# A graph and transformer layer on one core: histogram of the edges, the norms, the node table and the edge-pair products put at other places

## The chip, the cores and the metric

The kernel runs on one core of a Trainium2 chip. Five engines have a queue each: PE (matrix products; its weight loads are shown as PEld), DVE (vector), ACT (scalar functions), POOL (here constants, gathers and scatters) and SP (here loads and stores). They meet through semaphores. The metric is the device time of one execution in microseconds.

## The reference

x has 3125 nodes of 256 values, and there are 50,000 edges (src, dst), sorted by dst.

```
xn = layernorm(x)
gnn: h = xn @ W; deg = edges per dst + 1; dinv = rsqrt(deg)
     out[dst] += dinv[src] * dinv[dst] * h[src], self loops too; leaky_relu(out + b)
mix: 4 layers: x = x + linear_attn(layernorm(x)); x = x + gelu(layernorm(x) @ W1 + b1) @ W2 + b2
     (k: softmax over all nodes; q: softmax over each head)
x = x + gnn(xn) + mix(xn)
x = x + mixture_of_experts(layernorm(x))      (8 experts, top 1, limited capacity)
```

The first layer of mix takes a layernorm of xn, which is a layernorm already: both norms have the mean of x, and their factors depend on its variance alone.

## The kernel before, in words

The nodes are 25 tiles (t) of 125 rows, in five groups (g) of five tiles. A product of full accuracy is three products of 16-bit halves (`three`, L1503), so most operands exist as a high part, which ACT writes, and a low part, which DVE writes.

**The start.** SP loads the destinations and x in five groups. DVE (L1190 to L1233) turns the destinations into floats, takes `bn_stats` of each tile and the moments of all (`norm_all`, L1175), computes 1/sqrt in 12 small steps (`newton`, L888), and scales x in place (L1201). It then works on the edges: window bases, which edges miss their window, and the hash of dst into a quotient (EHI) and a remainder (EDN, EDT). It runs `norm_all` again on the scaled x, and splits the key and value weights with ACT (`kv_split`). POOL writes constants until `const_done` (L563).

**The histogram of dst** gives the degrees. A block (`block`) takes 20 columns of 128 edges: one-hot rows of the remainder, 125 wide, and of the quotient, 25 wide. PE multiplies them, 20 products into one bank (L1763). DVE writes the quotient rows in one instruction (L1238) and 11 of 20 remainder rows, one instruction each, with a 32-bit scalar (L1241). ACT writes the other nine as relu(1 - d*d): nine squares and a relu (L759, L762). There are 20 blocks and two buffers. They stand in a loop over g with z1 (the norm of layer 0), its transposes (`z1_t`, `z1_hi`, `z1_low`) and the key maxima (`km`):

```
            with pe.Fori(0, G) as g:
                for c in range(HQ):
                    for j in Z1_AT[c]:
                        z1_t(g, g * TG, j)
                    block(g * HQ + c, c % 2)
```

**The node table.** After the last block DVE takes the degrees' roots, scales x by them into ZN and ZN2 (L1272), ACT copies the high part (L780), DVE writes the low part (L1276), POOL stores each group to `node_table` (L575), and PE transposes the scaled tiles into AGG, the sums of the graph part (L1783, ACT L784). PE then makes the bias products of layer 0 (`biases`), and the loop over four layers starts.

**A layer** is `head` (the key row), `kv` and `context` for 25 tiles, `mid` (attention matrices, first queries), and five bodies, one per group. In the `kv` part of every layer ACT takes the exponential (L701) and the high part of v (L703), and DVE the low parts (L1010 to L1014); in the first 13 tiles (PEEL) both split the weights too (`split`). Of layer 0 nothing of `kv` stands ahead of the table.

**A body** has 16 units (first half: W1 and gelu, with the transposes and key maxima for the next layer and the queries of the next group beside them), the attention of the next group, and five steps y (second half: W2 for one tile, 25 products). The graph's edges go along: each body handles ten pairs of edge columns. POOL gathers the rows of a pair from the table into one of five slots (L598) and fetches pair q+5 once pair q is multiplied. DVE writes the one-hots of a body in one instruction of 16-bit pairs (L1161). PE multiplies pairs 0 to 9 in steps y by `P_AT` (three in the first, then 2, 2, 2, 1; L1749), and DVE adds each two pairs to AGG (`collect`, L1173), one per step y.

After the layers follow the graph part's product, the routing, and the experts.

## Time and profile before

| | us |
|---|---|
| median of 3 runs | 1864.52 (1864.16 to 1869.74) |
| the profiled execution, own time | 1865.38 |
| its span, first to last instruction | 1863.6 |
| busy: PE / DVE / ACT / POOL | 1475.4 / 1286.2 / 779.5 / 685.1 |
| mean granted clock of PE, share of full | 0.927 |

The span is what the views cut into stretches; the execution's own time is 1.8 us more. Busy times are sums over stages in which different engines are full.

### The profile page before, as it was taken

The page shows a single profiled execution, that of the slowest core. Times are in us where ns is not written, and L with a number is a line of the kernel's source. Part 1 is how long each engine was busy: PE and PEld are TensorE (multiplying, and loading weights), DVE is VectorE, ACT ScalarE, POOL GpSimd, SP SyncE. Part 2 cuts the span into 40 slices and gives each one's busy share as a digit, 9 for nine tenths or more (in the row PEclk, how much of TensorE's full clock was granted, in tenths as well). Part 3 has the DMA queues.
Part 4 walks back from the last instruction along what each step waited for, and adds up shares of the span by engine and source line. Part 5 has one row for each costly group of instructions (what it writes and reads, how often), then busy time and mean ns, then how long its engine had stood idle before and what let it go on. Part 6 is the DMA issues. An engine that isn't in the chain of part 4 may idle for free.

```text
span 1863.6 us, 37085 instructions
## 1 busy us (share of the span) xinstructions
PE 1475.4 (79%) x11825; PEld 1177.9 (63%) x11825; DVE 1286.2 (69%) x3979; ACT 779.5 (42%) x1723; POOL 685.1 (37%) x817
## 2 busy tenths in 40 slices
PE   0566979998778899986889999788999756439996
PEld 0454567777646777774667777456887536417774
DVE  7775677887566788856688885668776365516775
ACT  0775324444332444433244443324444301227663
POOL 2002303444600144462014446201555430357887
PEclk9999989999988999998899999889999976569998
DMA  4002501111301011121101112200222423054531
GB/s 123 1 0 80 171 4 38 55 53 55 95 20 43 21 55 54 55 74 54 46 13 56 53 55 74 60 1 12 64 62 63 81 53 116 24 159 128 148 109 28
DMA packets 70801, 114.45 MB, mean 61 GB/s; under 512 B 20235, under 2 KB 50819, under 8 KB 70648
## 3 DMA queue, kind: packets, MB, share of 16 engines
q0 software_dynamic: 33936, 68.55, 13.4%
q1 hardware_dynamic: 36712, 43.97, 8.0%
q8 instruction: 84, 1.38, 0.3%
q14 instruction: 69, 0.57, 0.1%
HBM read 97.25 MB, written 17.78 MB: 62 GB/s over the span
## 4 chain that ended last, share of the span: by engine, by line
PE 42%; DVE 18%; issue 18%; POOL 9%; ACT 8%; DMA 2%; DVEq 1%; SPq 0%; POOLq 0%; ACTq 0%
PE PA L1503 19%; PE PH L1503 8%; POOL GB L598 7%; ACT HFB L737 2%; PE PC L1749 2%; PE PC L1602 2%; PE PA L1864 1%; DVE HLB L1456 1%; PE PH L1763 1%; POOL dispatched L628 1%; PE PC L1731 1%; DVE QR L1054 1%; ACT HHB L734 1%; DVE ZN L919 1%; DMA GB<-node_table,IB 1%
## 5 line engine op out<-in xcount | busy, mean ns | idle before, releaser
L598 POOL DMA_INDIRECT GB<-node_table,IB x400 | 397.3, 993 | 96.1 <-issue 91.1
L1503 PE MATMUL PH<-Z2B,W1H 128*128 128x250 f16 (+2 forms) x1536 | 342.8, 311 | 38.1 <-DVE Z2B L1085 18.5
L596 POOL TENSOR_TENSOR PPAD<-PPAD 128x1 f32<-128x1 f32 x200 | 42.5, 212 | 741.7 <-PE PC L1749 726.7
L1503 PE MATMUL PA<-W2H,HHB 128*125 128x256 f16 (+1 forms) x928 | 253.4, 273 | 1.0
L1503 PE MATMUL PA<-W2H,HLB 128*125 128x256 f16 (+1 forms) x928 | 252.9, 273 | 0.0
L1503 PE MATMUL PA<-W2L,HHB 128*125 128x256 f16 (+1 forms) x928 | 252.9, 273 | 0.0
L1503 PE MATMUL PH<-Z2B,W1L 128*128 128x375 f16 (+2 forms) x768 | 238.2, 310 | 0.0
L1503 PEld LDWEIGHTS PH<-Z2B,W1H 128*128 128x128 f16 x1536 | 136.2, 98 | 138.9 <-ACT HFB L737 51.9
L723 ACT ACTIVATE Z2B<-PT 128x250 f16<-128x250 f32 x100 | 34.3, 379 | 406.7 <-PE PT L1660 406.6
L734 ACT ACTIVATE HHB<-PH,B1C 128x375 f16<-128x375 f32 (+1 forms) x320 | 170.2, 532 | 50.8 <-PE PH L1503 47.4
L1094 DVE TENSOR_TENSOR HLB<-HFB,HHB 128x375 f16<-128x375 f32 (+1 forms) x320 | 150.3, 479 | 29.3 <-ACT HFB L737 28.6
L737 ACT ACTIVATE HFB<-PH,B1C 128x375 f32<-128x375 f32 (+1 forms) x320 | 169.0, 528 | 0.0
L1503 PE MATMUL PA<-KVH,ZB 128*125 128x512 f16 x400 | 140.1, 392 | 1.3 <-issue 1.2
L1503 PEld LDWEIGHTS PA<-W2H,HHB 128*125 128x125 f16 (+1 forms) x928 | 126.6, 136 | 3.9 <-DVE HLB L1456 2.5
L1503 PEld LDWEIGHTS PA<-W2L,HHB 128*125 128x125 f16 (+1 forms) x928 | 126.5, 136 | 0.3
L1503 PEld LDWEIGHTS PA<-W2H,HLB 128*125 128x125 f16 (+1 forms) x928 | 126.5, 136 | 0.0
L1100 DVE SCALAR_TENSOR_TENSOR X<-PA,X 125x256 f32<-125x256 f32 (+1 forms) x100 | 42.1, 421 | 118.3 <-PE PA L1503 117.3
L1573 PE MATMUL PT<-ID,ZN 125*128 125x125 f32 x200 | 46.8, 341 | 84.6 <-DVE ZN L1248 44.6
L1749 PE MATMUL PC<-OH,GB 128*128 128x96 f16 x1600 | 86.9, 206 | 16.7 <-DMA GB<-node_table,IB 16.6
L1503 PEld LDWEIGHTS PH<-Z2B,W1L 128*128 128x128 f16 x768 | 74.9, 98 | 37.9 <-issue 1.1
L1573 PEld LDWEIGHTS PT<-ID,ZN 125*128 125x128 f32 x200 | 29.1, 174 | 100.5 <-DVE ZN L1248 44.7
L1749 PEld LDWEIGHTS PC<-OH,GB 128*128 128x128 f16 x1600 | 79.2, 98 | 20.6 <-DMA GB<-node_table,IB 13.7
(301 smaller groups left out, 3590.6 us busy)
## 6 DMA issues: line engine op xcount, KB each, us to landing
AB<-in_L_ffn_w SPq DMA_DIRECT2D x8, 1024.0 KB, 8.5
ZB<-in_L_ffn_w SPq DMA_DIRECT2D x8, 1024.0 KB, 7.7
GB<-node_table,IB POOLq DMA_INDIRECT x400, 2.8
SW<-in_L_mix_W SPq DMA_DIRECT2D x4, 1024.0 KB, 8.1
HHB<-in_L_mix_W SPq DMA_DIRECT2D x4, 1024.0 KB, 6.1
dispatched<-OH POOLq DMA_DIRECT2D x16, 249.9 KB
QTB<-dispatched SPq DMA_DIRECT2D x8, 451.5 KB
X<-in_x SPq DMA_DIRECT2D x5, 560.0 KB
```

The source lines that it names most:

```text
L596: pool.tensor_tensor(PPAD[:, 2 + q:3 + q], PPAD[:, 0:1], PPAD[:, 1:2], ALU.add)
L598: pool.indirect_dma_start(out=GB[:, s, i, :], out_offset=None, in_=TAB, in_offset=bass.IndirectOffsetOnAxis(ap=IB[:, 2 * q + i:2 * q + i + ...
L628: pool.indirect_dma_start(out=BUF, out_offset=bass.IndirectOffsetOnAxis(ap=SIX[:, t:t + 1], axis=0), in_=ROWI[:, t, :], in_offset=None, bo ...
L723: act.activation(Z2H[:, :, j * P:(j + 1) * P], halves(PT[j % 2][:, 0:2 * P]), ACT.Copy).then_inc(t2_hi, 1)
L734: act.activation(HH[:, f, t0 * P:(t0 + tn) * P], PH[u % 2][:, 0:tn * P], ACT.Gelu, scale=1.0 / WS, bias=B1C[:, f:f + 1]).then_inc(hh_done, 1)
L737: act.activation(HF[:, u % RING, 0:tn * P], PH[u % 2][:, 0:tn * P], ACT.Gelu, scale=1.0 / WS, bias=B1C[:, f:f + 1]).then_inc(gelu_done, 1)
L1094: dve.tensor_tensor(HL[:, f, cols], HF[:, u % RING, 0:tn * P], HH[:, f, cols], ALU.subtract).then_inc(hl_done, 1)
L1100: dve.scalar_tensor_tensor(tile(g, j), PA[(j + 1) % 2][0:P, 0:D], 1.0 / WS, tile(g, j), ALU.mult, ALU.add).then_inc(x2_done, 1)
L1503: ins = pe.matmul(o, st(a, c), mv(b, c), start=(start and n == 0), stop=(stop and n == 3 * k - 1), **kw)
L1573: ins = pe.transpose(PT[j % 2][:, h * P:(h + 1) * P], ZN[:, j, h * 128:(h + 1) * 128], ID[0:P, 0:P])
L1602: ins = pe.matmul(PC[h][:, 0:129], EXP[x][:, b, h * 128:(h + 1) * 128], VX[y][:, b, h, 0:129], start=False, stop=False, skip_group_check=True)
L1749: ins = pe.matmul(PC[q // 2 % 2][:, h * W:(h + 1) * W], GB[:, s, i, c:c + 128], OH[:, 2 * q + i, :], start=(h + q % 2 + i + part == 0), st ...
```

## The change

- The hash of dst moves ahead of everything on DVE. The remainder and the quotient are stored as two equal 16-bit values side by side (EDT2, EHI2), and DVE writes 13 remainder rows, 126 wide, in one instruction and the quotient rows, 26 wide, in a second, both on 16-bit pairs. ACT writes seven rows. There are three buffers. Five of the 20 blocks run while x loads, 15 beside z1, three per group, in straight code.
- One set of statistics serves both norms: `newton` runs on 50 columns, var + eps and var(1 + eps) + eps*eps. z1 is made from the raw x. x is scaled in place later, by `normal`.
- The bias products of layer 0 stand behind the blocks of group 1.
- The key-value part of layer 0 is straight code of its own. In it DVE takes the degrees' roots (after tile 1), scales x (`normal`, two tiles behind), writes the low part of the table (`table_low`, three behind), and does the work on edge windows in tiles 13 to 19. ACT writes the high part (`table`) and copies the own term (`own`, five behind), which PE makes from the table's 16-bit parts. POOL stores chunks of four tiles. The layer loop now holds a layer's `mid` and bodies and then the next layer's keys.
- In a body pairs 0 to 4 go behind units 6, 8, 10, 12 and 14, with two of the collects; pairs 5 to 9 stay in the steps y, one each, with collects in steps 0, 2 and 4. The bias products of the next layer move from units 5 and 6 to 3 and 4.
- SP's load of W2 for layer 0 waits for the degrees instead of the table.

```diff
-    Z1_AT = ((0, 1), (2, 3), (4,), ())
+    Z1_AT = ((0, 1), (2, 3), (4,))
     HQ = len(Z1_AT)
-    HA = 9
+    HA = 7
+    HD = EI - HA
+    HBUF = 3
+    PW2 = P + 1
+    CHUNK = 4
+    NCH = -(-T // CHUNK)
+    TAB_AT = 2
...
-    BIAS_AT = range(5, 7)
+    BIAS_AT = range(3, 5)
...
-    P_AT = ((0, 1, 2), (3, 4), (5, 6), (7, 8), (9,))
+    P_AT = range(6, 16, 2)
...
-        OHL = HHB[:, :].rearrange("p (b i n) -> p b i n", b=2, n=P)
-        OHH = HLB[:, 0:2 * HB * T].rearrange("p (b i n) -> p b i n", b=2, n=T)
-        th = lambda b: b[0:P, 0:TG * 2 * D].rearrange("p (j n) -> p j n", j=TG)
-        TH = (th(HHB[:, :]), th(HLB[:, :]))
+        OHD = HHB[:, 0:HBUF * HD * PW2].rearrange("p (b i n) -> p b i n", b=HBUF, n=PW2)
+        OHH = HLB[:, 0:HBUF * HB * (T + 1)].rearrange("p (b i n) -> p b i n", b=HBUF, n=T + 1)
+        OHA = HLB[:, HBUF * HB * (T + 1):HBUF * (HB * (T + 1) + HA * P)].rearrange("p (b i n) -> p b i n", b=HBUF, n=P)
...
+        TH = HLB[0:P, 0:2 * CHUNK * 2 * D].rearrange("p (b j n) -> p b j n", b=2, j=CHUNK)
...
-                for b in range(2):
-                    sp.wait_ge(tab_out[b], 32 * (3 - b))
+                sp.wait_ge(deg_mm, 1)
...
+            for c in range(NCH):
+                c0, c1 = c * CHUNK, min((c + 1) * CHUNK, T)
+                pool.wait_ge(tl_done, c1)
+                spread(pool, TAB.rearrange("(t p) n -> p t n", p=P)[:, c0:c1, :], TH[:, c % 2, 0:c1 - c0, :], P, tab_out[c % 2])
+                if c == 3:
+                    pool.wait_ge(neg_done, 3)
+                    pool.partition_all_reduce(FLG[:, :], FL1[:, :], 128, RMAX).then_inc(par_done, 1)
...
+                for i in range(HA):
+                    ins = act.activation(OHA[:, b, i, :], IOTA[:, 0:P], ACT.Square, bias=EDN[:, n * HB + HD + i:n * HB + HD + i + 1])
                 ins.then_inc(hist_sq, 1)
...
+            def table(t):
+                if 0 <= t < T:
+                    c, j = divmod(t, CHUNK)
+                    act.wait_ge(xs_done, t + 1)
+                    if c >= 2 and j == 0:
+                        act.wait_ge(tab_out[c % 2], 32 * (c // 2))
+                        act.wait_ge(xt_mm, (c - 1) * CHUNK)
+                    act.activation(TH[:, c % 2, j, 0:D], X[:, t, :], ACT.Copy, scale=DT[:, t:t + 1]).then_inc(th_done, 1)
+            def own(t):
+                if 0 <= t < T:
+                    act.wait_ge(xt_mm, t + 1)
+                    act.activation(AGG[:, :, t * P:(t + 1) * P], halves(PT[t % 2][:, 0:2 * P]), ACT.Copy).then_inc(agg_init, 1)
...
+            for n in range(G):
+                block(n, n % HBUF)
+            kv_split(0)
+            for g in range(G):
                 for c in range(HQ):
-                    block(g * HQ + c, c % 2)
+                    n = G + g * HQ + c
+                    block(n, n % HBUF)
                     for j in Z1_AT[c]:
                         z1_hi(g, g * TG, j)
-            act.wait_ge(deg_mm, 1)
-            for g in range(G):
-                if g >= 2:
-                    act.wait_ge(tab_out[g % 2], 32 * (g // 2))
...
+            head(0)
+            for t in range(T):
+                kv(0, t, t % 2)
+                if t < PEEL:
+                    split(0, t)
+                table(t - TAB_AT)
+                own(t - TAB_AT - 3)
...
+                    if u - 1 in P_AT and P_AT.index(u - 1) % 2:
+                        collect(it, P_AT.index(u - 1) // 2)
...
-                    collect(it, j)
+                    if j % 2 == 0:
+                        collect(it, 2 + j // 2)
...
+                        if t:
+                            block(t // TG - 1, (t // TG - 1) % HBUF)
...
+                if loaded:
+                    block(G - 1, (G - 1) % HBUF)
+                    dve.tensor_scalar(VR[:, 0, :], MV0[:, :, 1], EPS, None, ALU.add)
+                    ch(dve.tensor_scalar(VR[:, 1, :], MV0[:, :, 1], 1.0 + EPS, EPS * EPS, ALU.mult, ALU.add))
+                    newton(ch, QTF[:, 8 * T:10 * T], 0.0, HNT, HNI)
+                else:
+                    newton(ch, MV0[:, :, 1], EPS, DNT, DNI)
+            def block(n, b):
+                dve.wait_ge(hist_mm, n + 1)
+                dve.tensor_tensor(OHD[:, b, :, :].rearrange("p i (n b) -> p i n b", b=2),
+                                  IOTA[:, 0:PW2].rearrange("p (n b) -> p n b", b=2).unsqueeze(1).to_broadcast([128, HD, PW2 // 2, 2]),
+                                  EDT2[:, n * HB:n * HB + HD, :].unsqueeze(2).to_broadcast([128, HD, PW2 // 2, 2]), ALU.is_equal)
+                dve.tensor_tensor(OHH[:, b, :, :].rearrange("p i (n b) -> p i n b", b=2),
+                                  IOTA[:, 0:T + 1].rearrange("p (n b) -> p n b", b=2).unsqueeze(1).to_broadcast([128, HB, (T + 1) // 2, 2]),
+                                  EHI2[:, n * HB:(n + 1) * HB, :].unsqueeze(2).to_broadcast([128, HB, (T + 1) // 2, 2]),
+                                  ALU.is_equal).then_inc(hist_oh, 1)
...
+            for g in range(G):
                 for j in range(TG):
                     t = g * TG + j
-                    dve.tensor_scalar(ZN[:, j, :], tile(g, j), MV0[:, ds(t, 1), 0], DNT[:, 0, ds(t, 1)], ALU.subtract,
+                    dve.tensor_scalar(ZN[:, j, :], X[:, t, :], MV0[:, t, 0:1], HNT[:, 0, T + t:T + t + 1], ALU.subtract,
                                       ALU.mult).then_inc(z1_done, 1)
                 for c in range(HQ):
-                    block(g * HQ + c, c % 2)
+                    n = G + g * HQ + c
+                    block(n, n % HBUF)
                     for j in Z1_AT[c]:
                         z1_low(g, g * TG, j)
-                    if c == 2:
-                        for u in range(2 * KD):
-                            km(g, g, u)
-            dve.wait_ge(deg_mm, 1)
...
-                for j in range(TG * (g < G)):
-                    t = g * TG + j
-                    dve.tensor_scalar((ZN, ZN2)[g % 2][:, j, :], X[:, t, :], DT[:, t:t + 1], None, ALU.mult).then_inc(xs_done, 1)
-                if g >= 1:
-                    b = (g - 1) % 2
-                    dve.wait_ge(th_done, g)
-                    dve.tensor_tensor(TH[b][:, :, D:2 * D], (ZN, ZN2)[b][:, :, :], TH[b][:, :, 0:D], ALU.subtract).then_inc(tl_done, 1)
...
+                for u in range(2 * KD):
+                    km(g, g, u)
...
+            def degrees():
+                dve.wait_ge(deg_mm, 1)
...
+            def normal(t):
+                if 0 <= t < T:
+                    dve.tensor_scalar(X[:, t, :], X[:, t, :], MV0[:, t, 0:1], HNT[:, 0, t:t + 1], ALU.subtract, ALU.mult).then_inc(xs_done, 1)
+            def table_low(t):
+                if 0 <= t < T:
+                    c, j = divmod(t, CHUNK)
+                    dve.wait_ge(th_done, t + 1)
+                    dve.wait_ge(xs_done, t + 1)
+                    dve.scalar_tensor_tensor(TH[:, c % 2, j, D:2 * D], X[:, t, :], DT[:, t:t + 1], TH[:, c % 2, j, 0:D],
+                                             ALU.mult, ALU.subtract).then_inc(tl_done, 1)
...
+                if t < PEEL:
+                    split(0, t)
+                if t == TAB_AT - 1:
+                    degrees()
+                normal(t - TAB_AT)
+                table_low(t - TAB_AT - 1)
+                if PEEL <= t < PEEL + 7:
+                    windows(t - PEEL)
...
+                    if first and not final and u == P_AT[0]:
+                        pe.wait_ge(rt_done, (l + 2) * 2)
+                    if u in P_AT:
+                        pair(it, P_AT.index(u))
...
-                    for n in P_AT[j]:
-                        pair(it, n)
+                    pair(it, len(P_AT) + j)
...
+            for n in range(G):
+                block(n, n % HBUF)
+            for g in range(G):
                 for c in range(HQ):
+                    n = G + g * HQ + c
                     for j in Z1_AT[c]:
                         z1_t(g, g * TG, j)
-                    block(g * HQ + c, c % 2)
-                    if c == 2:
-                        for u in range(2 * KD):
-                            km(0, g, g, u)
+                    block(n, n % HBUF)
+                    for part in range(2 * c, 2 * c + 2) if g == 1 else ():
+                        biases(0, part)
...
+            def own(t):
+                if 0 <= t < T:
+                    c, j = divmod(t, CHUNK)
+                    pe.wait_ge(tl_done, t + 1)
+                    if t >= 2:
+                        pe.wait_ge(agg_init, t - 1)
+                    for h in range(KD):
+                        for part in range(2):
+                            k = part * D + h * 128
+                            ins = pe.matmul(PT[t % 2][:, h * P:(h + 1) * P], TH[:, c % 2, j, k:k + 128], IDH[0:P, 0:P],
+                                            start=(part == 0), stop=(part == 1))
+                    ins.then_inc(xt_mm, 1)
...
+                    if first:
+                        own(t - TAB_AT - 3)
+                if first:
+                    for t in range(T - TAB_AT - 3, T):
+                        own(t)
+                    pe.wait_ge(agg_init, T)
...
```

`windows(i)` is the edge work of L1204 to L1224 without the hash, cut into eight pieces.

## Rows read from the trace of the kernel before

**Rows 1.** Stretches: us, busy us by engine, granted clock, DMA share, GB/s.

```profile
56.00:158.00 102.00, 69.12 (x491) 55.50 (x491) 73.98 (x312) 81.02 (x220) 0.00 (x0) 1.00 0.00 0
...
181.00:192.50 11.50, 10.69 (x45) 8.95 (x44) 0.60 (x4) 1.67 (x2) 9.86 (x19) 1.00 0.89 252
...
192.50:246.50 54.00, 49.42 (x340) 31.92 (x341) 36.05 (x96) 22.11 (x58) 12.20 (x16) 1.00 0.37 118
```

**Rows 2.** Timeline of the start: start us, us, engine, line, operation, [idle before].

```profile
9.61 1.70 POOL L563 MEMSET OH<- 128x1920 f16 x1
...
17.40 1.73 DVE L1181 BATCH_NORM_STATS2 CN<-X 125x6 f32<-125x256 f32 x5 [1.22 <-DMA X<-in_x]
...
23.57 8.15 DVE L1201 TENSOR_SCALAR X<-X,CN,DNT 125x256 f32<-125x256 f32 x25
...
39.39 0.58 DVE L1224 CAST REL<-GB 128x800 f16<-128x800 f32 x1
...
53.83 1.41 DVE L937 SCALAR_TENSOR_TENSOR KVL<-SKV,G,KVH 128x512 f16<-128x512 f32 x2 [0.73 <-ACT KVH L669]
...
55.85 1.70 DVE L1248 TENSOR_SCALAR ZN<-X,CN,DNT 125x256 f32 x5 [0.55 <-DVE FLI L1231]
```

**Rows 3.** Timeline of the histogram: first blocks, last maxima, start of the degrees.

```profile
54.23 2.70 ACT L759 ACTIVATE HHB<-IOTA,GB 128x125 f16<-128x125 f16 x9
...
56.96 1.14 ACT L762 ACTIVATE HHB<-HHB 128x1125 f16<-128x1125 f16 x1
...
58.01 0.63 ACT L690 ACTIVATE ZB<-PT 128x250 f32 x2
...
58.06 1.88 DVE L1241 TENSOR_SCALAR HHB<-IOTA,GB 128x125 f16<-128x125 f16 x11
...
60.00 2.31 PE L1763 MATMUL PH<-HLB,HHB 128*125 128x25 f16 x20 [2.58 <-DVE HHB L1241]
...
62.16 1.07 PE L1573 MATMUL PT<-ID,ZN 125*128 125x125 f32 x4
...
149.38 1.21 PE L1563 MATMUL PA<-ZB,KVH 128*128 x4
...
151.87 0.87 DVE L994 TENSOR_REDUCE KM<-PA 128x375 f32 x2 [0.69 <-PE PA L1563]
...
157.63 0.18 DVE L891 TENSOR_SCALAR DNT<-PH 125x25 f32<-125x25 f32 x1 [2.51 <-PE PH L1774]
```

**Rows 4.** Chain of waits in time: a block's products in two loop turns.

```profile
79.71 2.31 PE PH L1763 x20
...
99.54 2.31 PE PH L1763 x20
```

**Rows 5.** Chain of waits: three edge pairs and two transposed tiles.

```profile
306.45 1.02 PE PC L1749 x24
...
318.16 0.43 PE PT L1660 x4
```

**Rows 6.** Costliest groups: edge-pair products; busy, mean ns | idle before.

```profile
L1749 PE MATMUL PC<-OH,GB 128*128 128x96 f16 x1600 | 86.9, 206 | 16.7 <-DMA GB<-node_table,IB 16.6
```

**Rows 7.** Stretch of the units of a middle body of layer 0.

```profile
374.00:395.00 21.00, 17.33 (x124) 11.76 (x124) 19.49 (x65) 17.11 (x41) 7.10 (x9) 1.00 0.16 44
```

**Rows 8.** Line of the edge one-hot: ns min/median/max, first, last start.

```profile
L1161 DVE TENSOR_TENSOR OH<-IOTA,REL x20: 1142/1151/1160, 282.4 to 1447.1; 128x1920 f16<-128x1920 f16 x20
```

**Rows 9.** Timeline of DVE in the key-value stage of layer 0.

```profile
197.06 0.29 DVE L1010 TENSOR_SCALAR QS<-QS 125x256 f16<-125x256 f32 x1 [4.24 <-ACT QS L701]
...
214.67 0.29 DVE L1010 TENSOR_SCALAR QS<-QS 125x256 f16<-125x256 f32 x1
...
215.67 0.74 DVE L956 SCALAR_TENSOR_TENSOR W1L<-SW,G,W1H 128x512 f16<-128x512 f32 x1
```

**Rows 10.** Timeline of ACT in the key-value stage.

```profile
198.59 0.51 ACT L675 ACTIVATE QOH<-SQO,G 128x256 f16<-128x256 f32 x1
```

**Rows 11.** Timeline of DVE at a turn of the layer loop.

```profile
521.76 0.17 DVE L1004 TENSOR_REDUCE KX<-KM 128x2 f32<-128x20 f32 x1 [2.80 <-issue]
```

More of the change, by code:

```diff
@@ L785, in _, with keys @@
-            act.wait_ge(tab_out[0], 96)
-            act.wait_ge(tab_out[1], 64)
-            def layer(l, final=False):
+            head(0)
[5 more added lines that the diff above has]
+                own(t - TAB_AT - 3)
+            for t in range(T - TAB_AT, T):
+                table(t)
+            for t in range(T - TAB_AT - 3, T):
+                own(t)
+            def keys(l):
@@ L794, in layer @@
                         kv(l, r * PER + PEEL + i, (PEEL + i) % 2)
+            def layer(l, final=False):
                 mid(l)
@@ L811, in _ @@
                 layer(l)
+                keys(l + 1)
             layer(L - 1, final=True)
@@ L1228, in _ @@
+            ch0 = Chain(dve, d_head, 0, LN + 1)
+            dve.wait_ge(const_done, 1)
+            norm_all(ch0, x_in)
             ch0.end()
             kv_split(0)
[L1230 to L1242 removed]
@@ new lines, in _ @@
+            biases(0)
+            head(0)
+            dve.wait_ge(rt_done, 2)
+            dve.tensor_copy(B1C[:, :], B1N[:, :])
+            for t in range(T):
+                kv(0, t, t % 2)
+                if t < PEEL:
[6 more added lines that the diff above has]
+                    windows(t - PEEL)
+            for t in range(T - TAB_AT, T):
+                normal(t)
@@ L1284, in layer, with keys @@
+            for t in range(T - TAB_AT - 1, T):
+                table_low(t)
+            windows(7)
+            dve.wait_ge(agg_init, T)
+            def keys(l):
                 head(l)
@@ L1319, in layer @@
                     km(G - 1, (l + 1) * G + G - 1, u)
-            biases(0)
             with dve.Fori(0, L - 1) as l:
                 layer(l)
+                keys(l + 1)
             layer(L - 1, final=True)
@@ L1700, in body @@
                     unit(it, u)
-                if first and not final:
-                    pe.wait_ge(rt_done, (l + 2) * 2)
+                    if first and not final and u == P_AT[0]:
+                        pe.wait_ge(rt_done, (l + 2) * 2)
+                    if u in P_AT:
+                        pair(it, P_AT.index(u))
                 if not first and not final:
@@ L1762, in block @@
                 for i in range(HB):
-                    ins = pe.matmul(deg, OHL[:, b, i, :], OHH[:, b, i, :], start=False, stop=False, skip_group_check=True)
+                    o = OHD[:, b, i, 0:P] if i < HD else OHA[:, b, i - HD, :]
+                    ins = pe.matmul(deg, o, OHH[:, b, i, 0:T], start=False, stop=False, skip_group_check=True)
                 ins.then_inc(hist_mm, 1)
-            with pe.Fori(0, G) as g:
+            for n in range(G):
+                block(n, n % HBUF)
@@ L1787, in layer, with keys @@
+            def keys(l, first=False):
                 pe.wait_ge(wlk_done, (l + 1) * KD)
                 head(l)
-                for t in range(PEEL):
+                for t in range(T if first else PEEL):
                     kv(l, t, t % 2)
@@ L1794, in layer @@
                         bias_out(l)
-                with pe.Fori(0, (T - PEEL) // PER) as r:
-                    for i in range(PER):
-                        t = r * PER + PEEL + i
-                        kv(l, t, (PEEL + i) % 2)
-                        context(l, t - 1, (PEEL + i - 1) % 2)
+                    if first:
+                        own(t - TAB_AT - 3)
+                if first:
+                    for t in range(T - TAB_AT - 3, T):
+                        own(t)
+                    pe.wait_ge(agg_init, T)
+                else:
+                    with pe.Fori(0, (T - PEEL) // PER) as r:
+                        for i in range(PER):
+                            t = r * PER + PEEL + i
+                            kv(l, t, (PEEL + i) % 2)
+                            context(l, t - 1, (PEEL + i - 1) % 2)
                 context(l, T - 1, (T - 1) % 2)
+            def layer(l, final=False):
                 pe.wait_ge(rows_done, l + 1)
@@ L1832, in layer @@
                     km(l + 1, G - 1, (l + 1) * G + G - 1, u)
-            for part in range(NF // 2 + len(BIAS_AT)):
-                biases(0, part)
             pe.wait_ge(rt_done, 2)
+            keys(0, first=True)
             with pe.Fori(0, L - 1) as l:
                 layer(l)
+                keys(l + 1)
             layer(L - 1, final=True)
```

135 lines of the change are left out of this document (52 added, 83 removed).

## The prediction

> **What bounds the kernel now.** I read four views in this order: the stretches of the span with each engine's busy time, the timeline of the start, the chain of waits, and the costliest groups.
>
> The stretches [rows 1] show three parts ahead of the first feed-forward body in which no engine is near full. From 56 to 158 us (z1 tiles, histogram, key maxima) PE is busy 69, ACT 81 and DVE 74 of 102 us: they wait for each other in turn. From 181 to 192.5 PE alone works (10.7 of 11.5 us, the bias products) and everything else stands. From 192.5 to 246.5 (keys and values of layer 0) PE is busy 49.4 of 54 us, DVE 36 and ACT 22, so DVE has 18 us free there.
>
> The timeline of the start [rows 2] is one engine long: DVE takes statistics of x as it lands (last group at 17.40), scales x (8.15 us), works on the edges (until 39.97), repeats the statistics on the scaled x, and begins z1 at 55.85. The histogram [rows 3, 4] is a loop of 19.8 us per group (99.54 - 79.71) with four blocks. Its long link is ACT: nine squares and one relu, 2.70 + 1.14 = 3.84 us per block, against 2.5 on DVE (11 compares, and the wide one ahead of them) and 2.31 on PE. It ends at 157.63, where the degrees' Newton steps start; scaled nodes, table, own terms and biases then run until 192.5.
>
> In the bodies the second half (y) is PE without a gap, and an edge pair costs 1.02 / 3 = 0.34 us there [rows 5]. PE also waits 16.6 us in all for gathers ahead of a pair [rows 6], because pairs 5 to 9 can be fetched only once pairs 0 to 4 have freed their slots, and all ten stand in the same half. In the first half (units) of a middle body DVE is busy 19.5 and PE 17.3 of 21 us [rows 7].
>
> **Part 1, start to z1.** Now DVE hashes the edges first (three operations), widens two tables (0.58 us each [rows 2]), and waits for const_done, which POOL gives at 11.3 us (its memset at 9.61 + 1.70). So statistics begin at 11.3 and not with the first x. Five groups of 1.73 us = 8.7. Between them come five histogram blocks. One block on DVE is now two compares of 16-bit pairs, 1638 and 520 elements. The one-hot of the same form takes 1.15 us for 1920 elements [rows 8], about 0.15 + 1920 x 0.00052; so 1.0 + 0.42, overlapped 1.3 us, for 2.5 before. Five are 6.5. Aggregation and Newton took 4.44 us (19.13 to 23.57 [rows 2]); with two more operations and 50 columns I take 4.9. End: 11.3 + 8.7 + 6.5 + 4.9 = 31.4, plus 0.3 for handoffs. The split of the key and value weights follows (2.5 us as at 52.7 to 55.24 [rows 2]): z1 starts at 34.2 for 55.85, **-21.7**. The second statistics, the scaling of x and 7 us of edge work leave this path. ACT runs the same five blocks from about 12.6 (a table load ahead), each 7 x 0.30 + 0.92 = 3.05 us, and ends at 28, so it is covered; but its next block stands behind its half of the weight split (until 33.4) and ends at 36.4, 0.9 late.
>
> **Part 2, z1 and the 15 blocks left.** Per group, from DVE's last key maximum: z1 1.7 (55.85, five [rows 2]), DVE block 1.3, PE block at 3.05, 2.31 long, two z1 transposes of 0.55 each [rows 3], PE block 6.45 to 8.75. ACT meanwhile goes block (3.05), two copies, block, ready at 9.95; PE's third block runs 10.0 to 12.3; the four maxima with their products take 3.45 (149.28 to 152.74 [rows 3]). Sum 15.75 for 19.8, with ACT's relu still ending last once per group. Five groups and the 0.9: 79.7. In group 1 PE now also makes the bias products (10.5 us: 32 + 8 + 4 matmuls, rows 1), of which ACT-bound waits hide about 0.8: +9.7. End 34.2 + 79.7 + 9.7 = 123.6; I carry 123.8. The phase takes 89.6 for 101.8, **-12.2**.
>
> PE's matmuls here run at half rate: four transposes take 1.07 us, later 0.43 [rows 3, 5]: that is 1.2 GHz and then 2.4, although the column of the granted clock reads 1.00 over both. I keep 1.2 GHz, since 68% busy did not raise it before. The other bound is a rise to 2.4 GHz: PE block 1.2, transposes 0.22, maxima 2.0; the ACT-DVE chain then gives about 12 per group, 18 us less.
>
> The Trainium skill (TensorE: Matmul & The Clock Gate, "Part 1: The HAM clock gate") says that activity releases the throttle, and that sustained matmul work brings full clock. By that rule the denser phase would run at 2.4 GHz; in this trace PE, busy on end through a block and four transposes (60.00 to 63.2 [rows 3]) and 68% of a phase of 102 us, kept the slow rate, so the rule does not settle it.
>
> **Part 3, from degrees to the keys.** 157.6 to 192.5 was 34.9 us. Its bias products are in part 2, its table work in part 4; what stays is DVE's bias additions and the key row, 0.8. **-34.1**. SP is no longer held by the table, so W2 of layer 0 is issued near 124 and needed some 25 us later: nothing waits.
>
> **Part 4, keys and values of layer 0.** DVE gets, per tile, the scaling of x (0.33 apart: 8.15 / 25 [rows 2]) and the table's low part (0.34), and ACT the table's high part and the own term. What decides is their order. DVE's scaling stands behind its key-value work (1.0 us, 214.67 to 215.67) and weight split (0.74 [rows 9]); ACT's table copy waits for it, and ACT's next exponential stands behind that copy and the own copy. From the end of the scaling to DVE's next tile: ACT 0.40 (scaled by a pointer, 0.51 long at 198.59 [rows 10]), 0.30 (0.63 for two [rows 3]), 0.38, handoffs, = 1.1. So a tile with a split lasts 1.0 + 0.74 + 0.41 + 1.1 = 3.3 us, and PE (under 2.0 busy + four small matmuls) waits. The sum from 124.6: lead-in to the first DVE tile 4.6 (192.5 to 197.06 [rows 9]); tiles 0 and 1 with the degrees (15 small steps, 3.0) 5.8; tiles 2 to 4 with the row chains 11.0; tiles 5 to 12 8 x 3.3 = 26.4; tiles 13 to 19 with the edge windows (8.25 us of edge work in rows 2, less the 1.8 done earlier or dropped, so 6.4, half in the stall) 18.8; tiles 20 to 23 4 x 2.55 = 10.2; the last tile, two scalings, three table tiles and their round trips PE, ACT 5.1. Sum 82 for 54: **+28**. mid of layer 0 then starts at 206.6 for 246.5. The bounds: 68 if the ACT round trip were hidden (DVE's work alone), and 102 if PE fell to 1.2 GHz in its gaps (4.0 us per tile). POOL issues seven table chunks, then the 16 zero fills and ten gathers, some 25 us after the stage's end; the first one-hot needs them 35 us after it, so that is covered.
>
> **Part 5, spread pairs.** Five pairs (1.7 us) move from the full PE half to the units, with two collects; the slot of pair 5 comes free ten units earlier, so the 16.6 us of waits go. In the units the cover is thin: PE 17.3 + 1.7, DVE 19.5 + 0.7 of 21 us. I charge +0.6 in a first body (+0.5 for the bias products ahead of ACT's weight split), +1.3 in a middle body, +0.5 in layer 3, where DVE has room. By body: first 3 x 0.6, middle 6 x 0.4, fourth 3 x 1.6, last 3 x 3.0, layer 3 11.7 (about 1.2 per body and the longest of the gather waits): **-29.7**. Bounds: -50 if nothing is paid in the units (20 x 1.7 + 16.6), 0 if the units lengthen by all of it.
>
> The loop over layers now turns between keys and mid instead of ahead of the keys. A turn cost DVE 2.80 us and then PE nearly as much [rows 11]; two turns stay, elsewhere: 0, between -6 and +6.
>
> The Trainium skill (Runtime: NRT & Kernel Launch, "Instruction fetch mechanics") says that a taken branch out of the fetched window stalls while straight code is prefetched; by it the turns cost the same wherever they stand, and the unrolled histogram costs nothing.
>
> **Sum.** -21.7 - 12.2 - 34.1 + 28.0 - 29.7 = -69.7 against the profiled execution's own 1865.38 us (span 1863.6): 1795.7. That execution is 0.9 above the median of the runs, so 1795 us.
>
> **Rivals.** A: the histogram phase reaches 2.4 GHz (speaks for it: PE's share rises from 68% to over 80%; against: the slow rate at 68% busy all through that phase before): 1795 - 18 = 1777. B: PE falls to 1.2 GHz in the key-value stage (for: gaps of 1.3 us a tile; against: a unit half with PE busy 17.3 of 21 us shows 1.00 [rows 7]): +20, 1815. C: the spread pairs give nothing, since PE and DVE, nearly full in the units, pay for each pair and collect there (for: rows 7; against: first bodies and layer 3 are emptier, and the gather waits go in any case): 1795 + 30 = 1825. D, slower: in the units PE stands at pair 0 for a gather that isn't there, ACT's two PH banks run dry and the clock falls. It decides from 70 / 20 = 3.5 us per body; a whole unit half at 1.2 GHz costs some 12 us, so 20 bodies 240 less 70: 2035; six such bodies would turn the sign. Against it: the slots of pairs 0 to 4 come free all through the y half before, and POOL, which fetches, is busy only 7.1 of the 21 us that follow [rows 7]. E: the pair compares run at one element per cycle instead of two (+1.0 us per block, all under ACT except five at the start): +6, 1801.
>
> **Chances.** Forecast and E together 0.58, A 0.12, B 0.12, C 0.15, D 0.03. The range 1762 to 1832 leaves out D and the outer ends of A and C. A measurement tells 0.3% (5.6 us) from no change; only D ends on the other side, and a sum of bad ends (part 4 at 102, part 5 at 0) is still 1845, faster. Faster 0.96, same 0.01, slower 0.03.
>
> **What would show it.** z1's first DVE row near 34 us; 20 histogram blocks with DVE pieces of 1.0 and 0.4 us; last key maximum near 124; DVE tiles of 3.3 us with ACT's exponential as what it waits for; mid near 207; no gather waits ahead of a pair, and bodies shorter by 0.4 to 3 us. Wrong would be: half-rate transposes gone from the histogram (A), 512-column matmuls of 0.42 us apart in the stage (B), bodies of the old length (C).

## The result, and the profile after

The kernel before took 1865.08 us (median of 4 runs beside the new ones, 1864.16 to 1869.74), the changed one 1815.63 us (4 runs, 1814.68 to 1822.61): a ratio of 0.9738, 95% interval 0.9709 to 0.9767. That is 49.4 us faster. The forecast was 1795: its sign and range held, and 20.6 us of the gain that it foresaw are missing.

The page of the changed kernel, its engines and clock:

```profile
span 1814.5 us, 36066 instructions
...
PE 1478.3 (81%) x11875; PEld 1197.3 (66%) x11875; DVE 1243.7 (69%) x3713; ACT 770.4 (42%) x1702; POOL 685.8 (38%) x821
...
PEclk9999899999897999989799999889999975569998
```

Six stretches of it, with each engine's busy time: histogram; keys and values of layer 0; mid to the first unit; and the first halves of bodies 1, 2 and 3 of layer 0.

```profile
34.40:119.02 84.62, 67.37 (x435) 54.46 (x435) 45.75 (x106) 52.35 (x143) 0.00 (x0) 1.00 0.00 1
119.02:201.63 82.61, 58.28 (x439) 37.97 (x440) 61.95 (x174) 39.21 (x108) 10.35 (x17) 0.98 0.24 76
201.63:237.24 35.61, 26.99 (x165) 24.83 (x164) 26.59 (x90) 6.72 (x15) 18.70 (x32) 0.72 0.50 157
237.24:263.90 26.66, 22.70 (x194) 16.68 (x195) 19.52 (x59) 19.02 (x41) 11.63 (x16) 1.00 0.16 45
285.10:311.30 26.20, 23.13 (x199) 17.56 (x200) 23.52 (x78) 17.95 (x43) 13.38 (x19) 1.00 0.22 61
332.60:363.30 30.70, 24.62 (x199) 18.40 (x200) 23.69 (x78) 17.93 (x43) 13.65 (x19) 0.94 0.18 51
```

Against [rows 1] PE is now busy 67.4 of 84.6 us in the histogram (80%, was 68), and in the key-value stage it has lost its place as the bound (58 of 83, was 49 of 54). The last two rows hold the surprise: bodies 2 and 3 execute the same instructions, with 23.13 and 24.62 us of PE, but the third takes 4.5 us more.

The same halves of the kernel before, for bodies 1 to 3, are even:

```profile
279.60:303.70 24.10, 21.03 (x155) 14.72 (x156) 19.09 (x57) 18.58 (x41) 0.00 (x0) 1.00 0.00 1
326.60:351.50 24.90, 21.82 (x160) 15.63 (x161) 22.95 (x76) 17.71 (x43) 6.30 (x9) 1.00 0.12 36
374.60:399.60 25.00, 21.71 (x160) 15.64 (x161) 22.95 (x76) 17.54 (x43) 6.50 (x9) 1.00 0.12 34
```

VectorE's timeline of the changed kernel, at the start, in the key-value stage, at the third body and at the mids of layers 0, 1 and 3:

```profile
12.39 1.73 DVE L1218 BATCH_NORM_STATS2 CN<-X 125x6 f32<-125x256 f32 x5
14.04 0.99 DVE L1235 TENSOR_TENSOR HHB<-IOTA,Z2B 128x1638 f16<-128x1638 f16 x1
14.95 0.42 DVE L1238 TENSOR_TENSOR HLB<-IOTA,Z2B 128x520 f16<-128x520 f16 x1
...
34.40 1.70 DVE L1267 TENSOR_SCALAR ZN<-X,CN,QTB 125x256 f32<-125x256 f32 x5
...
73.56 1.70 DVE L1267 TENSOR_SCALAR ZN<-X,CN,QTB 125x256 f32<-125x256 f32 x5
...
88.53 1.70 DVE L1267 TENSOR_SCALAR ZN<-X,CN,QTB 125x256 f32<-125x256 f32 x5
...
119.02 0.15 DVE L1036 TENSOR_REDUCE KX<-KM 128x2 f32<-128x20 f32 x1
...
146.25 0.29 DVE L1042 TENSOR_SCALAR QS<-QS 125x256 f16<-125x256 f32 x1 [0.72 <-ACT QS L714]
...
149.44 0.29 DVE L1042 TENSOR_SCALAR QS<-QS 125x256 f16<-125x256 f32 x1 [0.72 <-ACT QS L714]
...
201.63 0.23 DVE L1054 RECIPROCAL RS<-PC 128x1 f32<-128x1 f32 x2 [3.05 <-PE PC L1679]
...
336.73 0.06 DVE L937 MEMSET PAD<- 125x1 f32 x1 [3.49 <-issue]
...
534.64 0.23 DVE L1054 RECIPROCAL RS<-PC 128x1 f32<-128x1 f32 x2 [4.32 <-PE PC L1679]
...
1203.70 0.23 DVE L1054 RECIPROCAL RS<-PC 128x1 f32<-128x1 f32 x2 [0.80 <-PE PC L1679]
```

The start and the key-value stage read as forecast: compares of 0.99 and 0.42 us, z1 at 34.40, tiles 3.19 us apart with ScalarE's exponential as what VectorE waits for. A histogram group takes 15.0 us (88.53 - 73.56). The stall of 3.49 us has no releaser (`issue`: the engine waits for nothing that the profile shows). The chain of waits of the changed kernel names the instruction ahead of it:

```profile
332.88 0.07 DVE AB L1208
332.94 0.03 issue
332.98 0.07 DVEq L1378
333.05 3.52 issue
336.57 0.08 DVEq L1378
```

L1378 is `with dve.Fori(1, G - 2) as g`, VectorE's loop over the middle bodies: the engine stands at the loop's turn (DVEq is its sequencer). The chain at the turn of the layer loop, which now lies between the keys and mid:

```profile
529.74 0.04 DVEq L1392
...
530.47 0.50 PE PC L1673 x6
530.97 3.23 issue
534.20 0.40 PE PC L1679 x2
```

Here VectorE's own turn passes at once (L1392), and TensorE stands 3.23 us, in which two packets of code start on queue q14 and one on q8. In the kernel before, VectorE and then TensorE stood at this turn:

```profile
518.65 2.97 issue
521.62 0.09 DVEq L1322
...
521.94 2.88 issue
524.82 1.01 PE PT L1581 x4
```

Over the whole span, from one key row to the next (us, before and after):

| from key row of layer | to | before | after | difference | forecast |
|---|---|---|---|---|---|
| start | 0 | 192.5 | 119.0 | -73.5 | -67.9 |
| 0 | 1 | 329.2 | 357.5 | +28.3 | +22 |
| 1 | 2 | 333.9 | 336.1 | +2.2 | -6 |
| 2 | 3 | 328.5 | 336.5 | +8.0 | -6 |
| 3 | end | 679.5 | 665.3 | -14.2 | -11.7 |

So the stages ahead of the layers gave more than forecast, and layers 0 to 2 came out 28 us above it. Layer 3 and what follows gave their share. Layer 3 stands behind the layer loop; it has a body loop too, of some 230 VectorE instructions by the trace's count, and in every kernel that keeps this loop its turn took less than 0.4 us from the branch to the next instruction.

### The profile page after: what moved, and what is told of

Its sections match the earlier page's. It is cut to its first block, busy times and chain, and to the rows that moved or that the text cites. A ratio compares the mean times of both kernels' runs of the same rounds, so it can differ in the third digit from the quotient of the medians.

```text
span 1814.5 us, 36066 instructions
## 1 busy us (share of the span) xinstructions
PE 1478.3 (81%) x11875; PEld 1197.3 (66%) x11875; DVE 1243.7 (69%) x3713; ACT 770.4 (42%) x1702; POOL 685.8 (38%) x821
## 3 DMA queue, kind: packets, MB, share of 16 engines
q0 software_dynamic: 33936, 68.55, 13.9%
## 4 chain that ended last, share of the span: by engine, by line
PE 53%; DVE 18%; issue 9%; ACT 6%; POOL 2%; DVEq 1%; DMA 1%; SPq 0%; POOLq 0%; ACTq 0%
PE PA L1574 24%; PE PH L1574 15%; PE PC L1821 3%; ACT HFB L750 2%; DVE HLB L1527 2%; PE PC L1673 1%; POOL dispatched L641 1%; DVE ZN L951 1%; PE PT L1710 1%; PE PC L1803 1%; DVE HLB L1126 1%; PE PA L1953 1%; PE PT L1644 1%; ACT HHB L747 1%; PE PT L1731 1%
## 5 line engine op out<-in xcount | busy, mean ns | idle before, releaser
L611 POOL DMA_INDIRECT GB<-node_table,IB x400 | 392.1, 980 | 91.2 <-issue 73.3
L1574 PE MATMUL PH<-Z2B,W1H 128*128 128x250 f16 (+2 forms) x1536 | 348.0, 315 | 31.7 <-DVE Z2B L1117 17.9
L609 POOL TENSOR_TENSOR PPAD<-PPAD 128x1 f32<-128x1 f32 x200 | 48.0, 240 | 678.1 <-PE PC L1821 667.8
L1574 PEld LDWEIGHTS PH<-Z2B,W1H 128*128 128x128 f16 x1536 | 141.5, 99 | 120.4 <-ACT HFB L750 33.2
L1126 DVE TENSOR_TENSOR HLB<-HFB,HHB 128x375 f16<-128x375 f32 (+1 forms) x320 | 151.6, 482 | 27.0 <-ACT HFB L750 26.5
L1821 PE MATMUL PC<-OH,GB 128*128 128x96 f16 x1600 | 100.7, 206 | 1.5 <-DVE RF L980 1.5
L1821 PEld LDWEIGHTS PC<-OH,GB 128*128 128x128 f16 x1600 | 89.9, 98 | 7.1 <-issue 2.2
L1574 PE MATMUL PH<-QOH,ZB 128*125 128x256 f16 x400 | 92.6, 300 | 0.0
```

Of the source, the lines that this page charges most:

```text
L609: pool.tensor_tensor(PPAD[:, 2 + q:3 + q], PPAD[:, 0:1], PPAD[:, 1:2], ALU.add)
L611: pool.indirect_dma_start(out=GB[:, s, i, :], out_offset=None, in_=TAB, in_offset=bass.IndirectOffsetOnAxis(ap=IB[:, 2 * q + i:2 * q + i + ...
L1126: dve.tensor_tensor(HL[:, f, cols], HF[:, u % RING, 0:tn * P], HH[:, f, cols], ALU.subtract).then_inc(hl_done, 1)
L1574: ins = pe.matmul(o, st(a, c), mv(b, c), start=(start and n == 0), stop=(stop and n == 3 * k - 1), **kw)
L1821: ins = pe.matmul(PC[q // 2 % 2][:, h * W:(h + 1) * W], GB[:, s, i, c:c + 128], OH[:, 2 * q + i, :], start=(h + q % 2 + i + part == 0), st ...
```

## The experiments

**Shift the code.** 48 memsets of one column are added on VectorE, so that its later code moves; apart from the buffer that they write nothing else changes.

```diff
+            for i in range(24):
+                dve.memset(SPARE[:, i:i + 1], 0.0)
...
+            for i in range(24, 24 + 24):
+                dve.memset(SPARE[:, i:i + 1], 0.0)
             dve.wait_ge(const_done, 1)
```

> The changed kernel with 48 one-column memsets of VectorE added in its idle time of the start (24 while it waits for the edges, 24 while it waits for const_done), so that its loops stand 47 instructions later in its program. In the trace after, VectorE stood 3.44 to 3.49 us without a releaser at the start of the third body of layers 0 to 2, once per layer, and the third body's first half took 30.5 to 31.4 us against 26.2 in the second. Theory T (that stall is the fetch of code at the turn of the body loop, and depends on where the loop lies in the program): the stall goes, 3 x about 3.9 = 11.7 us less, some 1804. Rival R (the stall belongs to the spread pairs or their collects, whatever the place of the code): no difference, 1815. If the memsets delay the start, up to 2 us more in either case.

Measured 1801.74 us, ratio 0.9651 (0.9613 to 0.969): 13.9 less. The same stretch of the shifted kernel, and VectorE's row at its third body:

```profile
332.60:359.00 26.40, 22.85 (x197) 17.29 (x198) 23.48 (x77) 18.39 (x43) 13.41 (x19) 1.00 0.20 60
```

```profile
333.85 0.06 DVE L940 MEMSET PAD<- 125x1 f32 x1 [0.26 <-issue]
```

48 useless instructions made the kernel 14 us faster: the three stalls are gone (26.4 us, for 30.7), and the key row comes no later (118.6 us, for 119.0). R falls.

What the engine stands for shows in the transfer queues. These are all the queues that moved anything in the second pass of layer 0's body loop, first in the changed kernel (333 to 386 us), then in the shifted one (333 to 382 us): packets, MB, share.

```profile
q0 software_dynamic: 967, 2.65, 17.7%
q14 instruction: 5, 0.04, 0.3%
```

```profile
q0 software_dynamic: 969, 2.66, 18.7%
```

Where the loop stalls, packets of code arrive on q14, one of them inside the stall; where it does not, none comes in the whole pass. So it is in all runs here: in each of the 15 turns with a stall of over 3 us one or two packets start on q14 within the stall, and in the 12 turns of such a loop without one q14 carries none until the loop is over.

**Write the loops out,** in the changed kernel and in the one before, on three engines.

```diff
-            with dve.Fori(0, L - 1) as l:
+            for l in range(L - 1):
...
-                with dve.Fori(1, G - 2) as g:
+                for g in range(1, G - 2):
```

> The changed kernel with the loop over layers and the body loop written out on TensorE, ScalarE and VectorE; the arithmetic and its order are the same. Theory T (part of the gain went to loop turns): the body turn gives back 11.7 us; the turn ahead of mid (idle before the reciprocals of layers 0, 1, 2: 3.05, 4.32, 4.54 us against 0.80 in layer 3, which has no turn) 9.5 us; and the slower start of the bodies behind it (mid to first unit 35.6, 36.8, 37.8 us against 33.7 in layer 3) 9.1 us: together 30, some 1785. Rival R (turns cost no more than before, the missing gain is in the halves of the bodies): at most 5 us less, 1810 or more. If straight code of this length were fetched late, slower than 1815.

> The kernel before with the same two loops written out on the same three engines. Its trace shows 2.80 and 2.57 us of VectorE without a releaser ahead of the key row of layers 1 and 2, 3.3 and 2.3 us more from there to mid than in layers 0 and 3, and no stall at its body turn. Theory T: 11 us less, some 1854, so that written out the change is worth 1854 - 1785 = 69 us, its forecast. Rival R: the same gain by flattening in both kernels (5 or 11 each), and the distance stays near 49.

Measured 1775.51 us (ratio 0.9513, 0.9481 to 0.9545) and 1850.06 us (0.9911, 0.9883 to 0.9939). (The loop over keys, and those of SP and GpSimd, stay loops.) With these two written out the change is worth 74.6 us, where T said 69; with them as loops it is worth 49.4. So 25 us of it were spent on the loops: most of it on their turns, some on their bodies, as follows. One part of T fell: the wait of 3.13 us ahead of mid of layer 0 stays in the written-out kernel, so it belongs to the longer tail of the key-value stage and not to a turn; in layers 1 and 2 it goes to 0.80. The time still came out 10 us below T's, for a reason I had not named: the first halves of middle bodies are 1.0 us shorter when written out (26.3 to 25.3; in the kernel before only 0.3). VectorE's collects show it: each reads its window's base, and ahead of its 100 additions VectorE stands without a releaser for 23.5 us in the changed kernel and for 9.6 in the written-out one. These are the line's answers (us, times), of the changed and then the written-out kernel:

```profile
  issue: 23.5, 66
```

```profile
  issue: 9.6, 36
```

In the kernel before, the same idle time fell as far, from 17.5 to 2.9 us, and the halves gained only 0.3. That the changed kernel gains more because its collects now stand in the full half is argued, and no run takes the collects apart from the rest.

**Pairs late.** The changed kernel with the spread of the pairs undone; the bias products stay at units 3 and 4.

```diff
-    P_AT = range(6, 16, 2)
+    P_AT = ((0, 1, 2), (3, 4), (5, 6), (7, 8), (9,))
...
-                    pair(it, len(P_AT) + j)
+                    for n in P_AT[j]:
+                        pair(it, n)
```

> The changed kernel with the ten edge pairs and their collects all in the second half of each body, as in the kernel before; everything else as after. Its body loop on VectorE stands at the same place in the program. My forecast for the spread pairs was 29.7 us: 1845. From the halves of the bodies in the two traces (first halves 0.6 to 1.3 us longer, second halves 1.7 to 1.8 shorter, 3.4 in the fourth bodies, and some 3 in the last ones) I read 24: 1840. Rival C of the prediction (spread pairs give nothing): 1815. On the stall at the third body: T says it stays (same place), R says that it goes with the spread pairs.

Measured 1848.98 us, ratio 0.9908 (0.9875 to 0.9942): the spread pairs are worth 33.4 us, rival C is dead, and my reading from the halves (24) was too low. In layer 3 and what follows alone it is 14.4 (from mid to the end 625.2 us, for 610.8). The stall at the third body is still there (3.46, 3.20 and 3.45 us), without any pair in the units: R is dead too.

**Bias products back.**

```diff
-    BIAS_AT = range(3, 5)
+    BIAS_AT = range(5, 7)
...
-    P_AT = range(6, 16, 2)
+    P_AT = range(7, 16, 2)
```

> The changed kernel with the two bias products of the first bodies back at units 5 and 6, where the kernel before had them (the change put them at 3 and 4), and the five early pairs at units 7, 9, 11, 13, 15 in place of 6, 8, 10, 12, 14. VectorE's body loop stands at the same place in the program. With the pairs late the first halves of the first bodies of layers 0 to 2 still took 25.7, 27.2 and 25.7 us, for 24.1 in the kernel before: theory T2 (the moved bias products cost 1.6, 3.1 and 1.6 us, since ScalarE has just loaded a table there and has no results in hand): 6 us less, 1809. Rival (the later start costs nothing, those first halves are long for the low clock of TensorE behind mid): no difference, 1815. If the last pair at unit 15 frees its slot too late for the gathers, up to 5 us more.

Measured 1808.40 us (5 runs), ratio 0.9693 (0.9671 to 0.9715): 7.2 less. By the trace the first bodies' first halves of layers 0 to 2 took 26.1, 25.8 and 25.8 us for 26.7, 28.0 and 27.6: 4.6 of the 7.2 come from there. Most of the rest is the other half of the edit: with the pairs one unit later, the fourth bodies' first halves took 24.9 for 25.6, and some of the middle ones 25.8 for 26.2. The first bodies hold moved pairs too, and layer 2's took only 26.5 in the shifted and the later-table kernel; so 4.6 is an upper bound for the bias products, and the run does not part them from the pairs.

**Table work one tile later.**

```diff
-                table(t - TAB_AT)
-                own(t - TAB_AT - 3)
+                table(t - TAB_AT - 1)
+                own(t - TAB_AT - 4)
...
-                table_low(t - TAB_AT - 1)
+                table_low(t - TAB_AT - 2)
```

> The changed kernel with ScalarE's table copy of a tile, VectorE's low part of it and the own-term product one tile later in the keys and values of layer 0; the same instructions, and the same place of all loops in the program. In the trace after ScalarE stands 0.9 to 1.9 us for VectorE's scaling of x ahead of each table copy, its next exponential stands behind it, and VectorE then waits 0.72 us for that: a tile lasts 3.19 us (3.3 forecast). Theory T3 (the round trip decides, as the prediction has it): the round trip goes and VectorE's own work, 2.5 us with a weight split, is left: 0.7 us less in each of some 20 tiles, 14 us less, 1802, and mid of layer 0 near 188. Rival (an engine's own work decides, TensorE's near 2.4 us with gaps or ScalarE's 2.3): under 4 us, 1812.

Measured 1803.68 us, ratio 0.967 (0.9642 to 0.9698): 12.0 less (the copies behind the last tile moved along). VectorE and ScalarE in this kernel's key-value stage:

```profile
144.73 0.29 DVE L1042 TENSOR_SCALAR QS<-QS 125x256 f16<-125x256 f32 x1 [0.23 <-ACT QS L714]
...
147.11 0.29 DVE L1042 TENSOR_SCALAR QS<-QS 125x256 f16<-125x256 f32 x1
...
149.43 0.29 DVE L1042 TENSOR_SCALAR QS<-QS 125x256 f16<-125x256 f32 x1
```

```profile
144.86 0.51 ACT L784 ACTIVATE HLB<-X,DT 125x256 f16<-125x256 f32 x1
```

In these tiles the table copy waits for nothing, and a tile lasts 2.3 to 2.4 us for 3.19. The stage takes 73.0 us (82.6), so 9.6 of the 14 expected; most tiles with edge windows gained 0.3 us or less. The mechanism of part 4 is shown.

**Everything together.**

> The written-out form of the changed kernel (1775.5 us) with both edits of the two other runs of this call. If each is worth what its theory says and they add: 1775.5 - 14 - 6 = 1755. If neither holds, 1775.

Measured 1756.25 us (4 runs, 1754.70 to 1757.14), ratio 0.9412 (0.9388 to 0.9437). The edits add. This version beats both kernels: 109 us below the one before, 59 below the changed one.

**Where the loop stands.** The next three write out only the loop over layers, so that three copies of the body loop stand at three places in VectorE's program. In the first nothing else is done; in the other two it is the kernel before, with 44 and with 97 memsets ahead.

> The changed kernel with only the loop over layers written out on TensorE, ScalarE and VectorE; the body loops stay loops, and each layer now has its own copy of the body loop at a place of its own in VectorE's program. The shifted kernel (1801.7) has all loops and no stall at the body turn; with all written out it is 1775.5. Theory T: the layer turn ahead of mid costs 7 us in each of layers 1 and 2 (3.5 to 3.7 us before the reciprocals, and 2.8 in the slower start behind them), so 14 less than the shifted kernel, 1788, and no stall of 3.5 us at any third body, as none of the three copies starts where that loop started in the changed kernel (by the positions in the compiled program, modulo 256: 211, 156 and 101, where it was 56). Rival (position is chance, the stall belongs to the loop): 1788 + 11.7 = 1799.

> The kernel before with the loop over layers written out, and 44 one-column memsets of VectorE ahead of its first instruction. Its body loop of layer 0 (301 instructions) then starts at instruction 824 of VectorE's program, exactly where that of the changed kernel stood when it stalled; those of layers 1 and 2 start at 1796 and 2767 (modulo 256: 56, then 4 and 207). Nothing of the change is in it. Theory T: a stall of about 3.5 us without a releaser at the third body of layer 0, and none in layers 1 and 2. Rival (the stall comes with the change's own instructions): none in any layer. The time: 1850 with both loops written out, plus 4, plus 1 or 2 for looped bodies: 1856.

> The same with 97 memsets, so that layer 1's body loop starts at instruction 1848 = 824 + 4 x 256 and layer 0's and 2's at 877 and 2819 (modulo 256: 109, 56 and 3). The Trainium skill (Runtime: NRT & Kernel Launch, Instruction fetch mechanics) says that an engine holds two pages of 256 instructions and that a taken branch out of them waits for a fetch: by that rule the stall repeats with a period of 256 instructions, and is now in layer 1 and in no other. If the absolute place decides, or the start of a page's fill, no layer stalls. About 3 us later at the start, for the memsets outlast the wait for the edges: 1859.

Measured 1786.38 us (ratio 0.9588, 0.9564 to 0.9613), 1863.07 us (1.0001, 0.9983 to 1.0018) and 1850.39 us (0.992, 0.9893 to 0.9947). The first is near its 1788 by luck: a stall that was not expected came, and the layer turns gave back more than the 14 us expected. The second was expected at 1856 and the third at 1859, so both times missed, by 7 and by 9 us. VectorE's rows in the second of them, a kernel with nothing of the change in it:

```profile
380.27 0.06 DVE L908 MEMSET PAD<- 125x1 f32 x1 [4.39 <-issue]
...
1038.26 0.06 DVE L908 MEMSET PAD<- 125x1 f32 x1 [3.33 <-issue]
```

By the first instruction of the loop in the compiled program (its length is 299 instructions, 301 in the kernel before; two of the places are one higher in the expectation), and the stall in us:

| kernel | layer 0 | layer 1 | layer 2 |
|---|---|---|---|
| before (one loop) | 910, none | none | none |
| changed (one loop) | 824, 3.49 | 3.44 | 3.44 |
| shifted (one loop) | 871, none | none | none |
| changed, layers written out | 723, 3.55 | 1692, none | 2661, none |
| before, 44 memsets | 824, 4.39 | 1795, none | 2766, 3.33 |
| before, 97 memsets | 877, none | 1848, none | 2819, none |

Put where the changed kernel's loop stood, the old loop stalls as well, and its two stalls cost 12.7 of the 14.9 us that the written-out layer loop had given (1863.1 against 1850.4); the two third bodies show 10.1 of them (first halves 30.3 and 29.8, for 25.0). But theory T missed two entries: it foresaw no stall at 723 and none at 2766. And the rule of 256 failed at 1848, which is 824 + 4 x 256. The place decides, but by what rule is open. At 723 a second gap without a releaser, of 1.33 us, follows the first.

## Why the prediction came out as it did

**Part 1 (-21.7).** Held: z1 at 34.40 for 34.2. The compares measured 0.99 and 0.42, so rival E did not occur. The statistics began a microsecond late (12.39 for 11.3), and less was lost behind them.

**Parts 2 and 3 (-12.2, -34.1).** The key row came at 119.0 for 124.6, 5.6 us better: a group took 15.0 us, not 15.75, the bias products added 9.2 to their group for 9.7, and the 0.9 for a late ScalarE did not come. Rival A did not occur, though TensorE was busy 80% of this phase. Four transposes still took 1.07 us:

```profile
78.72 1.07 PE L1644 MATMUL PT<-ID,ZN 125*128 125x125 f32 x4
```

The 0.43 that the prediction sets against it comes from the chain of waits, which starts later than the first of them; in the timeline the same four take 0.59 (317.99). The lower clock is seen either way.

**Part 4 (+28).** 82.6 us for 82, tile 3.19 for 3.3, and the later-table run showed the mechanism; without the round trip the stage took 73.0, where the prediction's bound was 68. Rival B did not occur: the stretch's granted clock is 0.98.

**Part 5 (-29.7).** Measured -33.4 by undoing the spread, and no gather shows any more among what TensorE waits for ahead of a pair (16.6 us before), so rivals C and D did not occur. The charge in middle bodies was as forecast (first halves 24.9 to 26.2, +1.3). The charge for the moved bias products was mis-sized: +0.5 per first body, for 1.5 to 2.1 on average by the traces (4.6 between the changed kernel and its bias run, at most; 6.2 between the kernel before and the pairs-late run, where no pair stands in the units; each over three bodies). ScalarE had just drawn level with TensorE there: in layer 0 it now waits 1.50 us for the fourth unit's products, where before it waited for none there, and 0.93 at the seventh (now 0.24).

**The step that failed** is the one costed at nothing: "two turns stay, elsewhere: 0, between -6 and +6". It had two holes.

- The layer loop's turn. Writing out this loop took 15.4 us from the shifted kernel, although one stall of a body loop came back in it (first half of the third body 32.9 for 26.2, 6.7 us): 22 us for two turns. In the kernel before (with 97 memsets, key row 1.1 us late) it took 14.9 + 1.1 = 16. So by this estimate a turn ahead of mid costs about 3 us more than one ahead of the keys, which is the upper end of the bound of 6. It is a difference of differences between kernels whose runs spread by up to 9 us, and writing the loop out also takes away addresses read by its register, in both. [rows 11] shows VectorE's 2.80 us alone; TensorE's 2.88 stands in the chain of before, shown above. What stands behind the turn now is mid: its first unit came 36.8 and 37.8 us behind it in layers 1 and 2, at a granted clock of 0.71 and 0.70, and 32.8 and 34.1 us behind it, at 0.84 and 0.75, where the layer loop was written out. That this is the whole of the difference is argued.
- The turn of the body loop was not in the sum at all, since its stall before was only 0.22 us. Moved by 86 instructions in VectorE's program (910 to 824), it stalled for 3.5 us, and the shift by 47 that took the stall away gave 13.9 us in three layers. The bound should have held it: the trace before showed what a turn can cost [rows 11], and the change rewrote all that stands ahead of the loop.

The Trainium skill (Runtime: NRT & Kernel Launch, "Instruction fetch mechanics") says that a branch to a page not in the current two-page window forces a fetch. The trace agrees so far: packets of code arrive inside the stalls, and none in a loop that turns freely. From it I argued that turns cost the same wherever they stand, which does not follow: by its pages of 256 instructions a loop of 299 lies in two of them or in three, as its start falls. Nor do fixed pages explain the table. Counted from the program's first instruction, the loops at 824 and 871 both lie within two pages (768 to 1279), and only the first stalls; and wherever pages begin, 824 and 1848 lie alike in them, and only 824 stalls. Shown is that the place of the loop makes the stall, and that code is fetched in it; which places need the fetch stays open.

The account of the missing 20.6 us: body turns +13.9, layer turns +6 (the estimate above), bias products at most +3 to +5 above their charge of 1.5, key-value stage +0.6, ahead of the key row -5.6, spread pairs -2.2 (33.4, for the 31.2 that part 5 holds without the bias charge). That is 16 to 18; the other 3 to 5, or somewhat more, are not assigned. The slower start behind mid of layer 0 (35.6 us for 33.1, at a granted clock of 0.72) is the likely place, and it was not tested.

## What to carry to other kernels

When a change adds or removes code ahead of a loop, look at the loop's turn in the new trace: a row without a releaser, with the loop's own line ahead of it in the chain. Here 48 idle instructions were worth 14 us and two written-out loops 40, beside 49 for the change itself. As the rule of the place is open, the place has to be tried. Where two engines hand work to each other inside one tile, delay the hand-over by a tile: here that was 12 us for no instruction. And size a detour of TensorE by what its consumer has in hand at that moment, not by its own length.

## What the chip showed that I had not expected

- A loop of some 300 VectorE instructions turned with 0.2 to 0.3 or with 3.1 to 4.4 us of stall, by its place alone; in a half in which TensorE and VectorE are each busy for nine tenths that costs 4 to 7 us.
- Packets on the instruction queue q14 tell the two apart: 5 in the second pass of a loop that stalled, none in one that did not.
- With the loops written out, VectorE's idle time without a releaser ahead of the 100 collects fell from 23.5 to 9.6 us, and in the kernel before from 17.5 to 2.9. That it is the address read by the loop's register is argued.
- TensorE, busy 67.4 of 84.6 us, stayed at the lower of its two clocks through the histogram (two transposes 0.66 us, for 0.38 in the bodies), with the granted clock's column at 1.00 throughout.
- GpSimd's last memset of the start began at 10.54 us, 0.93 later than before [rows 2], with VectorE's edge work now beside it; that this is the reason was not tested.
